# An attention and expert kernel whose prologue stores and loads the first group of heads by itself

## Chip, cores and metric

One core of a Trainium2 chip. The metric is the device time of one execution in microseconds (us); the times before are the median of 3 runs.

## The reference, cut to what matters

```python
# x: 4 sequences of 1024 tokens, 128 channels; 16 heads of 8 channels
x = x + layernorm(attn(layernorm(x)))     # causal attention, q and k rotated by position (RoPE)
x = x + layernorm(ffn(layernorm(x)))      # attention without a mask or rotation, then 8 experts, one per token

q, k, v = split(x @ W_qkv + b_qkv)
q = rotate(q, cos, sin); k = rotate(k, cos, sin)
p = softmax(q k^T / sqrt(8) + causal)     # per head
out = (p v) @ W_proj + b_proj
```

## The kernel before

The attention runs as eight **jobs**: layer 1 for the four sequences (causal), then layer 2 for the four. A job is cut into four **groups** of four heads (G = 4, HG = 4), and one group of one job is a **period** u. In a period TensorE forms the scores of 128 keys by 512 queries per head, ScalarE takes the exponential, and TensorE multiplies by the values; for the period after it, TensorE forms the scores once more only so that VectorE can take each query's maximum (L555, L786). The negated maxima are split in three bf16 parts, turned by TensorE and brought by DMA (the item "turn", L483) into extra rows of the query stack, where they are added by the matmul itself.

Queries and keys are kept as three bf16 parts each (`cut`, L396 to L403: "sum" finishes the rotation, pieces "0" to "3" make the parts). A score is a product over a **stack** of 9 part pairs by 8 channels, 72 rows (K3, Q3). [...] Two heads of a group lie in rows 0 to 71 of a stack, two in rows 56 to 127 (e = 0 and 1).

Everything is in an order written ahead: `plan()` makes a list of ticks, each engine walks it and takes the items that are its own, and `first_items()` is the part before the first period. All DMAs but the experts' are issued by one queue, SP's, in that order. So SP does for the first job: the loads of inputs and constants, six stores of q, six of k, load 0, load 1, the turns of period 0. Semaphores: `s_load` and `s_init` count all constant loads and all small preparations, and TensorE, ScalarE, VectorE and GpSimd wait for all of them before their first item. `split_done` tells SP that the parts of q or k are ready, `cut_out` that stores have landed, `stack_in` that a period's stacks are in, `rows_in` that a turn's rows are.

```python
                        sp.wait_ge(cut_out["q"], CUT_OUT * (n + 1))
                        sp.wait_ge(cut_out["k"], CUT_OUT * (n + 1))
```

With these two waits (L469, L470) load 0 of a job starts when all twelve stores of the job have landed. In the first job q is cut by VectorE and ScalarE, k by GpSimd, which also does the "sum" of k.

Of the kernel before, what the change touches and what calls it, by code (L numbers as in the profile page):

```python
# [7 lines left out]
F32 = mybir.dt.float32  # L8
BF16 = mybir.dt.bfloat16
# [6 lines left out]
P = 128  # L16
# [12 lines left out]
INIT_ROWS = 2  # L29
INIT_ALL = 15  # L30
# [8 lines left out]
CUT_OUT = 16 * 2 * NPART  # L39
STACK_IN = 16 * 4  # L40
# [17 lines left out]
STACK_ROWS = (slice(0, STACK), slice(P - STACK, P))  # L58
# [49 lines left out]
def prep_items(n):  # L108
# [14 lines left out]
    for name, start in (("q", 0.95), ("k", 1.4)):  # L123
# [3 lines left out]
        out.append((1, {"q": 0.5, "k": 0.93}[name], ("out", n, name)))  # L127
# [95 lines left out]
def build_kernel(nc, x, consts, tables, biases, masks, w1, b1, w2, b2, key_rows, no_token, before, token_ids, out):  # L223
# [6 lines left out]
    q_d = scratch("q_scratch", [2, 2, TERMS, P // 2, T], BF16)  # L230
    k_d = scratch("k_scratch", [2, 2, TERMS, P // 2, T], BF16)
# [8 lines left out]
    with ExitStack() as whole:  # L240
# [26 lines left out]

        s_load = sem("s_load")
        s_rows = sem("s_rows")
        s_masks = sem("s_masks")  # L270
        s_init = sem("s_init")
        s_zero = sem("s_zero")
        s_tokens = [sem(f"s_tokens{b}") for b in range(B)]
# [12 lines left out]
        rope_cut, parts_cast = sem("rope_cut"), sem("parts_cast")  # L286
# [43 lines left out]
        idb = sb("idb", [P, P], BF16, att)  # L330
        MASKS = sb("MASKS", [P, 2, P], BF16, att)
# [10 lines left out]
        loads = [(CONST[:], consts), (BIAS[:], biases.unsqueeze(0).to_broadcast([P, 6 * C + E]))]  # L342
        for e in range(2):
            half = slice(64 * e, 64 * e + 64)
            loads += [(ROT[half], tables.rearrange("(d e r) a t -> e d r (a t)", d=D, e=2)[e]),
                      (COLP[half], consts.rearrange("(d e r) w -> e d r w", d=D, e=2)
                       [e][:, :, P + len(WEIGHTS) * C:P + len(WEIGHTS) * C + 10]),
                      (BV[:, e:e + 1], biases[2 * e * C:(2 * e + 1) * C].unsqueeze(1))]
# [80 lines left out]
        def at_first(it):  # L429

            return it[0] == "cut" and it[1] == 0 and it[2] == "q"
# [902 lines left out]
```

## Time and profile before

| what | value |
|---|---|
| median of 3 runs | 1685.8 us (1684.86 to 1686.85) |
| the profiled execution, its time | 1686.67 us |
| its span, first to last instruction | 1684.5 us |
| TensorE busy (matmul) | 1448.1 us, 86% of the span |
| VectorE, ScalarE, GpSimd busy | 69%, 59%, 28% |
| mean granted TensorE clock | 0.938 of 2.4 GHz |
| DMA queue of SP | 148.61 MB, 31.3% of 16 engines' time |

The time of an execution is its span and about 2 us around it. A busy share over the whole span says little here, since the program has a prologue, 32 periods and an expert part with different limits; the views further down look at stretches. In the tables of windows "us" is the length, then come the busy times of PE (TensorE), PEld (its weight loads), DVE (VectorE), ACT (ScalarE) and POOL (GpSimd) with instruction counts, the granted clock, the busy share of the core's 16 DMA engines, and what they moved.

### The profile page before, as it was taken

Reading aid. Unit: us, or ns where it says so; the run is one execution under the profiler, and the core shown is the slowest. Engines: PE = TensorE matmul, PEld = TensorE weight load, DVE = VectorE, ACT = ScalarE, POOL = GpSimd, SP = SyncE. Lnnn points to the kernel's source line nnn. Section 1 sums busy time; section 2 is a strip of 40 time slices with the busy share of each in tenths; the row PEclk is TensorE's granted clock in tenths of the full one; section 3 lists DMA queues with packets and bytes.
Section 4 is the critical chain, followed back from the end, with each engine's and each line's share of the span. In section 5 each row is a group of like instructions: output and inputs, shape, how many; then the busy total and the mean of one; then the engine's idle time right before and its main releaser. Section 6 shows DMA issues by size and latency. Waiting matters only on the chain. (4 is left out here: it accounts for less than half of the span.)

```text
span 1684.5 us, 26068 instructions
## 1 busy us (share of the span) xinstructions
PE 1448.1 (86%) x9456; PEld 541.8 (32%) x9456; DVE 1166.7 (69%) x1764; ACT 989.0 (59%) x2151; POOL 478.2 (28%) x677
## 2 busy tenths in 40 slices
PE   3069999999999898999899999999999999520997
PEld 1013333333433332222222222222222222120997
DVE  4166776677677678978788788888888885030665
ACT  0015665666566565677677777767777777400443
POOL 2205102522340522241204313013210003035566
PEclk9559999999999999999999999999999999855999
DMA  2610712623352272216112432126322201249331
GB/s 69 164 40 15 188 45 66 172 74 97 94 132 68 68 195 82 72 32 159 54 54 69 124 98 67 43 85 198 124 85 79 68 14 39 54 138 304 103 89 47
DMA packets 83672, 158.65 MB, mean 94 GB/s; under 512 B 13079, under 2 KB 42010, under 8 KB 83260
## 3 DMA queue, kind: packets, MB, share of 16 engines
q1 hardware_dynamic: 80220, 148.61, 31.3%
q0 software_dynamic: 3328, 8.41, 1.4%
q8 instruction: 74, 1.21, 0.3%
q14 instruction: 50, 0.41, 0.1%
HBM read 84.36 MB, written 80.25 MB: 98 GB/s over the span
## 5 line engine op out<-in xcount | busy, mean ns | idle before, releaser
L786 DVE TENSOR_REDUCE NM<-slot 128x2 f32<-128x1024 f32 (+3 forms) x896 | 956.8, 1107 | 275.4 <-PE slot L555 138.9
L747 ACT ACTIVATE PT<-stb 128x512 f32<-128x512 f32 (+3 forms) x1792 | 879.0, 554 | 386.4 <-PE stb L656 238.9
L656 PE MATMUL stb<-Q,K 75*128 75x512 bf16 (+6 forms) x1792 | 530.5, 364 | 11.7 <-ACT PT L747 6.4
L627 PE MATMUL OB<-PT,VG 128*32 128x512 f32 (+3 forms) x3584 | 441.1, 564 | 1.0 <-ACT PT L747 0.7
L555 PE MATMUL slot<-K,Q 64*128 64x512 bf16 (+3 forms) x1792 | 334.9, 371 | 78.0 <-DMA Q<-q_scratch 39.6
L656 PEld LDWEIGHTS stb<-Q,K 75*128 75x128 bf16 (+1 forms) x1792 | 146.0, 97 | 401.3 <-ACT PT L747 273.7
L555 PEld LDWEIGHTS slot<-K,Q 64*128 64x128 bf16 x1792 | 86.2, 93 | 411.4 <-issue 190.4
L892 POOL TENSOR_SCALAR NMP<-NM 128x16 bf16<-128x16 f32 x64 | 13.0, 204 | 717.5 <-DVE NM L793 467.3
L662 PE MATMUL stb<-MASKS,idb 128*128 128x128 bf16 x512 | 103.4, 221 | 0.0
L627 PEld LDWEIGHTS OB<-PT,VG 128*32 128x32 f32 x3584 | 70.9, 108 | 85.8 <-ACT PT L747 48.5
L1234 ACT ACTIVATE MID<-pH,WS 128x128 f32<-128x128 f32 x160 | 45.8, 368 | 62.0 <-PE pH L1259 62.0
L1259 PE MATMUL pH<-XTS,WS 128*128 128x128 f32 x320 | 81.2, 398 | 0.0
L1259 PEld LDWEIGHTS pH<-XTS,WS 128*128 128x128 f32 x320 | 77.7, 327 | 0.2 <-ACT XTS L1225 0.2
L562 PE MATMUL slot<-MASKS,idb 128*128 128x128 bf16 x512 | 75.3, 230 | 0.0
L698 ACT COPY NMT<-slot 48x128 bf16<-48x128 bf16 x64 | 16.5, 257 | 87.4 <-PE slot L570 87.3
L1157 DVE COPY WS<-W 128x1156 f32 x40 | 29.8, 745 | 48.9 <-issue 48.9
L1248 PE MATMUL pX<-CONST,XS 128*128 128x128 f32 x40 | 11.5, 286 | 56.9 <-DMA XS<-sorted_scratch 56.9
L921 POOL TENSOR_SCALAR bnr<-bn 128x8 f32<-128x8 f32 x20 | 5.0, 252 | 168.7 <-DVE bn L813 168.7
L662 PEld LDWEIGHTS stb<-MASKS,idb 128*128 128x128 bf16 x512 | 50.7, 99 | 6.2 <-issue 4.3
L1225 ACT COPY XTS<-pX 128x128 f32<-128x128 f32 x40 | 11.2, 281 | 69.4 <-PE pX L1248 69.4
L586 PE MATMUL slot<-XT,WP 128*128 128x512 f32 x96 | 47.4, 622 | 4.2 <-ACT XT L707 2.5
L1211 POOL DMA_INDIRECT out_dram<-YS,XS x40 | 48.0, 1200 | 8.0 <-issue 8.0
(120 smaller groups left out, 962.8 us busy)
## 6 DMA issues: line engine op xcount, KB each, us to landing
q_scratch<-partsq SPq DMA_DIRECT2D x48, 384.0 KB, 7.1
k_scratch<-partsk SPq DMA_DIRECT2D x48, 384.0 KB, 6.5
K<-k_scratch SPq DMA_DIRECT2D x64, 288.0 KB
Q<-q_scratch SPq DMA_DIRECT2D x64, 288.0 KB
heads_scratch<-OT SPq DMA_DIRECT2D x64, 256.0 KB, 6.7
sorted_scratch<-in_no_token SPq DMA_DIRECT2D x8, 962.5 KB
XS<-sorted_scratch SPq DMA_DIRECT2D x40, 192.5 KB, 2.4
Q<-NMT SPq DMA_DIRECT2D x256, 3.0 KB
```

What stands on the lines that cost most here:

```text
L555: last = nc.tensor.matmul(slot(it)[:, e * HALF:e * HALF + keys], Q3[PAIR_ROWS[e], u % BUFS, e, i * T + qt * P:i * T + (qt + 1) * P], K3[PA ...
L562: last = nc.tensor.matmul(slot(it)[:, at:at + P], idb[:], mask_q, start=False, stop=True, skip_group_check=True)
L586: last = nc.tensor.matmul(o[:, c:c + HALF], w, XT[:, c:c + HALF], start=True, stop=True)
L627: last = nc.tensor.matmul(OB[32 * j:32 * j + 32, off:HALF], VG[:, n % 2, kt, h, :], PT[:, m % 2, j, off:HALF], start=first, stop=last_of, ...
L656: last = nc.tensor.matmul(o[:, off:HALF], K3[SCORE_ROWS[e], u % BUFS, e, i * T + kt * P:i * T + (kt + 1) * P], Q3[SCORE_ROWS[e], u % BUFS, ...
L662: last = nc.tensor.matmul(o[:, off:off + P], idb[:], mask_k, start=False, stop=True, skip_group_check=True)
L747: nc.scalar.activation(PT[:, m % 2, j, off:HALF], stb[:, k % 3, off:HALF], ACT.Exp, scale=SCALE).then_inc(exp_done, 1)
L786: emptied(nc.vector.tensor_reduce(top_of[:, i::2, qt % 4], slot(it)[:].rearrange("p (e k) -> p e k", e=2)[:, :, 0:keys], AX.X, ALU.max, ne ...
L1157: nc.vector.tensor_copy(WS[:, u % DEEP, :], W[:, bass.ds(experts[u], 1), :].rearrange("p o w -> p (o w)"))\
L1211: nc.gpsimd.indirect_dma_start(out=out_rows, out_offset=bass.IndirectOffsetOnAxis(ap=XS[:, u, 3 * C:].bitcast(U32), axis=0), in_=YS[:, u, ...
L1234: last = nc.scalar.activation(MID[:, u % 2, f * P:(f + 1) * P], pH[:, u % 2, f * P:(f + 1) * P], ACT.Relu, bias=WS[:, u % DEEP, at:at + 1])
L1259: last = nc.tensor.matmul(pH[:, u % 2, f * P:(f + 1) * P], w_f, XTS[:, u % 2, :], start=True, stop=True)
```

## The change

1. **Layout.** The 128 channels of q and k lie on partitions group by group: partition = 32 g + 16 e + 2 d + i, where it was 64 e + 8 d + (2 g + i). The scratch tensors get a dimension for the group. A store takes the 32 partitions of one group (one item "out" per group, 24 stores in a job instead of 12, of half the size); a stack is loaded by three DMAs instead of two (72, 64 and 8 rows), since the order of the parts in rows 56 to 127 is changed. Tables, biases and weights are brought in that layout: 16 small loads where there were 4, and 12 copies of half a weight matrix instead of 6 of a whole one.
2. **Order of the prologue.** After the parts of k and of q, SP stores group 0 alone, loads period 0's stacks, then stores groups 1 to 3, then issues load 1 and the turns of period 0. The keys are projected and rotated before the queries, and VectorE does the "sum" of k.
3. **Signals.** `s_load` and `s_init` are parted: `s_const` (the weights), `s_turned` (the copies of weights), `s_small`, `s_ones`, `s_bvb`, and `s_load` for the small loads, for which VectorE waits only at the first rotation. The normalisation of the input no longer waits for them; the zeroing of K3 and Q3 and GpSimd's preparations stand behind it, and ScalarE begins with a copy of one column (`first_use`).

```diff
 def first_items():
-    out = [("stats", n, "n1"), ("norm", n, "n1"), ("side", n, "xt"), ("side", n, "q"), ("side", n, "qs"),
-           ("side", n, "k"), ("side", n, "ks")]
-    for piece in CUTS:
+    out = [("stats", n, "n1"), ("norm", n, "n1"), ("side", n, "xt"), ("side", n, "k"), ("side", n, "ks"),
+           ("cut", n, "k", "sum"), ("side", n, "q"), ("side", n, "qs"), ("cut", n, "q", "sum")]
+    for piece in CUTS[1:]:
         out += [("cut", n, "q", piece), ("cut", n, "k", piece)]
-    return out + [("out", n, "q"), ("out", n, "k"), ("load", 0), ("side", n, "v"), ("side", 0, "bias"), ("load", 1)]
+    out += [("out", n, "k", 0), ("out", n, "q", 0), ("load", 0), ("side", n, "v"), ("side", 0, "bias")]
+    for g in range(1, G):
+        out += [("out", n, "k", g), ("out", n, "q", g)]
+    return out + [("load", 1)]
...
-        loads = [(CONST[:], consts), (BIAS[:], biases.unsqueeze(0).to_broadcast([P, 6 * C + E]))]
-        for e in range(2):
-            half = slice(64 * e, 64 * e + 64)
-            loads += [(ROT[half], tables.rearrange("(d e r) a t -> e d r (a t)", d=D, e=2)[e]),
...
+        for g in range(G):
+            for e in range(2):
+                mine = slice(32 * g + 16 * e, 32 * g + 16 * e + 16)
+                loads += [(ROT[mine], turning[g, e]), (COLP[mine], wide[g, e][:, :, at:at + 10])]
...
             def _(sp):
                 sp.dma_start(XIN[:], x_t[0]).then_inc(xin_in, 16)
+                sp.dma_start(CONST[:], consts).then_inc(s_const, 16)
...
-                        _, n, name = it
+                        _, n, name, g = it
                         sp.wait_ge(split_done[name], n + 1)
-                        for e in range(2):
-                            for j in range(NPART):
...
-                                src = parts[name][64 * e:64 * e + 64, j, :].unsqueeze(1).to_broadcast([64, NPART, T])
-                                sp.dma_start(dst.rearrange("m p t -> p m t"), src).then_inc(cut_out[name], 16)
+                        for j in range(NPART):
+                            dst = q_d[n % 2, g][3 * j:3 * j + 3] if name == "q" else k_d[n % 2, g][j::NPART]
+                            src = parts[name][32 * g:32 * g + 32, j, :].unsqueeze(1).to_broadcast([32, NPART, T])
+                            sp.dma_start(dst.rearrange("m p t -> p m t"), src).then_inc(cut_out[name], 16)
...
-                        sp.wait_ge(cut_out["q"], CUT_OUT * (n + 1))
-                        sp.wait_ge(cut_out["k"], CUT_OUT * (n + 1))
...
+                        for name in "qk":
+                            sp.wait_ge(cut_out[name], CUT_OUT if u == 0 else CUT_OUT * G * (n + 1))
+                        if u >= BUFS:
                             sp.wait_ge(av_done, steps_before[u - BUFS + 1])
                         for stack, rows_of in ((K3, k_d), (Q3, q_d)):
-                            for e in range(2):
-                                rv = rows_of[n % 2, e].rearrange("m (d r) t -> (m d) r t", d=D)[:, 2 * g:2 * g + 2]
-                                sp.dma_start(stack[STACK_ROWS[e], u % BUFS, e, :], rv.rearrange("r i t -> r (i t)"))\
-                                    .then_inc(stack_in[u % BUFS], 16)
+                            rv = rows_of[n % 2, g].rearrange("m (e d i) t -> e m d (i t)", e=2, d=D)
+                            sp.dma_start(stack[0:STACK, u % BUFS, 0, :], rv[0]).then_inc(stack_in[u % BUFS], 16)
+                            sp.dma_start(stack[64:P, u % BUFS, 1, :], rv[1, 0:TERMS - 1]).then_inc(stack_in[u % BUFS], 16)
+                            sp.dma_start(stack[64 - D:64, u % BUFS, 1, :], rv[1, TERMS - 1]).then_inc(stack_in[u % BUFS], 16)
...
-                act.wait_ge(s_load, 16 * len(loads))
-                act.wait_ge(s_init, INIT_ALL)
+                act.wait_ge(s_small, 2)
+                nc.scalar.copy(first_use[:], epsilon[:])
...
+                def turn_weights():
+                    dve.wait_ge(s_const, 16)
+                    nc.vector.tensor_copy(idb[:], idf).then_inc(s_turned, 1)
...
+                        if it == ("stats", 0, "n1"):
+                            turn_weights()
...
+                        if it == ("norm", 0, "n1"):
+                            nc.vector.memset(K3[0:64, :, 1, :], 0.0).then_inc(s_zero, 1)
+                            nc.vector.memset(Q3[0:64, :, 1, :], 0.0).then_inc(s_zero, 1)
+                            dve.wait_ge(s_load, 16 * len(loads))
...
+                        if it == ("stats", 0, "n1"):
+                            first_values()
```

The order of three places as the program has it. SP's queue around the first stores, before: q_scratch and k_scratch are the scratch tensors, K and Q the stacks, and `L483` the turn's rows.

```order
L462 DMA q_scratch<-partsq 64x3x1024 x6
L462 DMA k_scratch<-partsk 64x3x1024 x6
L475 DMA K<-k_scratch 72x2048 x2
L475 DMA Q<-q_scratch 72x2048 x2
L475 DMA K<-k_scratch 72x2048 x2
L475 DMA Q<-q_scratch 72x2048 x2
L483 DMA Q<-NMT 3x4x128 x8
```

The same place in the change:

```order
L468 DMA k_scratch<-partsk 32x3x1024 x3
L468 DMA q_scratch<-partsq 32x3x1024 x3
L478 DMA K<-k_scratch 72x1x2048
L479 DMA K<-k_scratch 64x1x2048
L480 DMA K<-k_scratch 8x2048
L478 DMA Q<-q_scratch 72x1x2048
L479 DMA Q<-q_scratch 64x1x2048
L480 DMA Q<-q_scratch 8x2048
L468 DMA k_scratch<-partsk 32x3x1024 x3
L468 DMA q_scratch<-partsq 32x3x1024 x3
```

Two more pairs of stores like the last two, load 1 and then the turn's rows come behind it. Load 0 has moved ahead of 18 of the 24 stores; the turns stay behind all of them and behind load 1. The form of the stack loads has changed from 72x2048 to 72x1x2048 and 64x1x2048.

SP's queue for the tables, before:

```order
L436 DMA XIN<-in_x 128x8x128
L438 DMA CONST<-in_consts 128x1506
L438 DMA BIAS<-in_biases 128x776
L438 DMA ROT<-in_tables 64x1x2048
L438 DMA COLP<-in_consts 64x1x10
L438 DMA BV<-in_biases 128x1
L438 DMA ROT<-in_tables 64x1x2048
```

There the table of the rotation, ROT, comes in two halves of the form 64x1x2048; in the change it comes in eight pieces of 16x1x2048, each with its COLP, and BIAS and BV behind them.

VectorE's first instructions in the change (T1k, T2k and T1q, T2q are the two products of a rotation, XH is the normalised input):

```order
L820 BN_STATS bn<-XIN 128x6 x8
L823 BN_AGGR bn<-bn 128x2 x8
L779 CAST idb<-CONST 128x128
L784 COPY WP<-CONST 128x4x16 x12
L833 TENSOR_SCALAR XH<-XIN,bn,bnr 128x128 x8
L838 MEMSET K 64x3x1024
L839 MEMSET Q 64x3x1024
L877 SCALAR_TENSOR_TENSOR T1k<-slot,COLP,ROT 128x1024
L877 SCALAR_TENSOR_TENSOR T2k<-slot,COLP,ROT 128x1024
L406 TENSOR_TENSOR T1k<-T1k,T2k 128x1024
L877 SCALAR_TENSOR_TENSOR T1q<-slot,COLP,ROT 128x1024
```

Before, the two MEMSETs, the CAST and six whole COPYs stood ahead of the BN_STATS, T1q and T2q ahead of T1k and T2k, and the "sum" of the keys on GpSimd.

## Rows read from the trace of the kernel before

**Rows 1.** Windows of the program; us, busy by engine, PEclk, DMA share, GB/s
```profile
0.00:95.60 95.60, 19.35 (x77) 9.55 (x78) 29.36 (x52) 5.55 (x6) 20.25 (x21) 0.73 0.41 104
...
170.00:700.00 530.00, 504.64 (x3986) 189.87 (x3985) 384.83 (x507) 333.62 (x783) 148.52 (x227) 0.99 0.38 102
```

**Rows 2.** Timeline 49 to 96 us; start, duration, engine line op [idle before <-releaser]
```profile
49.38 8.57 SPq L462 DMA_DIRECT2D q_scratch<-partsq  x6
...
73.41 0.73 SPq L475 DMA_DIRECT2D K<-k_scratch  x2
...
81.26 0.29 PE L555 MATMUL slot<-K,Q 64*128 64x128 bf16 x2 [39.60 <-DMA Q<-q_scratch]
...
91.22 3.17 SPq L483 DMA_DIRECT2D Q<-NMT  x4
...
95.62 0.59 PE L656 MATMUL stb<-Q,K 75*128 75x512 bf16 x1 [4.72 <-DMA Q<-NMT]
```

**Rows 3.** Timeline 0 to 35 us, from the loads to the first rotation
```profile
1.50 2.62 DVE L770 MEMSET K<- 64x3072 uint32 x1 [0.60 <-issue]
...
18.04 0.23 DVE L773 CAST idb<-CONST 128x128 bf16<-128x128 f32 x1 [10.72 <-DMA BV<-in_biases]
...
18.18 1.09 DVE L775 COPY WP<-CONST 128x128 f32<-128x128 f32 x6
...
19.31 1.64 DVE L810 BATCH_NORM_STATS2 bn<-XIN 128x6 f32<-128x128 f32 x8
...
23.87 2.13 DVE L821 TENSOR_SCALAR XH<-XIN,bn,bnr 128x128 f32<-128x128 f32 x8 [2.24 <-POOL bnr L922]
...
28.20 1.28 ACT L707 ACT_TABLE_LOAD   x1 [28.20 <-PE slot L581]
...
34.32 1.28 DVE L862 SCALAR_TENSOR_TENSOR T1q<-slot,COLP,ROT 128x1024 f32<-128x1024 f32 x1 [8.31 <-PE slot L586]
```

**Rows 4.** Timeline 39 to 53 us, rotation and cutting of the first job
```profile
39.47 1.28 DVE L862 SCALAR_TENSOR_TENSOR T2k<-slot,COLP,ROT 128x1024 f32<-128x1024 f32 x1 [0.43 <-PE slot L586]
...
40.67 1.22 DVE L396 TENSOR_TENSOR T1q<-T1q,T2q 128x1024 f32<-128x1024 f32 x1
...
42.99 2.17 DVE L400 TENSOR_TENSOR T1q<-T1q,partsq 128x1024 f32<-128x1024 f32 x1 [1.11 <-ACT partsq L398]
...
44.17 1.90 POOL L892 TENSOR_SCALAR partsk<-T1k 128x1024 bf16<-128x1024 f32 x1
...
46.15 2.12 POOL L400 TENSOR_TENSOR T1k<-T1k,partsk 128x1024 f32<-128x1024 f32 x1
...
46.28 3.08 DVE L403 TENSOR_TENSOR partsq<-T1q,partsq 128x1024 bf16<-128x1024 f32 x1 [1.11 <-ACT partsq L402]
```

**Rows 5.** Timeline, and DMA issues of 0 to 48 us with KB and time to landing
```profile
0.74 0.45 SPq L436 DMA_DIRECT2D XIN<-in_x  x1
...
XIN<-in_x SPq DMA_DIRECT2D x1, 512.0 KB, 4.2
```

**Rows 6.** Windows of the prologue's transfers
```profile
8.00:16.00 8.00, 0.00 (x0) 0.00 (x0) 0.00 (x0) 0.00 (x0) 0.00 (x0) 1.00 0.54 115
...
51.00:73.00 22.00, 0.00 (x0) 0.00 (x0) 0.00 (x0) 0.00 (x0) 1.46 (x1) 0.50 0.92 212
...
75.00:85.00 10.00, 3.59 (x20) 1.19 (x20) 2.79 (x4) 0.00 (x0) 0.00 (x0) 0.50 0.75 227
...
62.00:63.00 1.00, 0.00 (x0) 0.00 (x0) 0.00 (x0) 0.00 (x0) 0.00 (x0) 0.50 0.96 297
```

**Rows 7.** Timeline and windows at a later store, 305 to 331 us
```profile
322.99 3.04 SPq L483 DMA_DIRECT2D Q<-NMT  x4
...
330.07 0.38 PE L656 MATMUL stb<-Q,K 75*128 75x512 bf16 x1
...
305.00:325.00 20.00, 19.71 (x167) 7.37 (x170) 15.41 (x17) 13.20 (x32) 9.05 (x9) 1.00 0.91 258
...
325.00:327.00 2.00, 2.00 (x22) 0.77 (x14) 0.76 (x3) 1.41 (x5) 0.53 (x1) 1.00 0.08 22
```

More of the change, by code:

```diff
@@ L38 @@
 CLEARS = 8
-CUT_OUT = 16 * 2 * NPART
-STACK_IN = 16 * 4
+CUT_OUT = 16 * NPART
+STACK_IN = 16 * 6
 ROWS_IN = 16 * HG
@@ L126, in prep_items @@
             out.append((int(place), place % 1, ("cut", n, name, piece)))
-        out.append((1, {"q": 0.5, "k": 0.93}[name], ("out", n, name)))
+        for g in range(G):
+            out.append((1, {"q": 0.5, "k": 0.93}[name], ("out", n, name, g)))
     return out
@@ L330, in build_kernel @@
         idb = sb("idb", [P, P], BF16, att)
+        first_use = sb("first_use", [P, 1], F32, att)
         MASKS = sb("MASKS", [P, 2, P], BF16, att)
@@ L340, in build_kernel @@
         OB = att.enter_context(nc.psum_tensor("OB", [P, HALF], F32))
-        loads = [(CONST[:], consts), (BIAS[:], biases.unsqueeze(0).to_broadcast([P, 6 * C + E]))]
-        for e in range(2):
-            half = slice(64 * e, 64 * e + 64)
-            loads += [(ROT[half], tables.rearrange("(d e r) a t -> e d r (a t)", d=D, e=2)[e]),
-                      (COLP[half], consts.rearrange("(d e r) w -> e d r w", d=D, e=2)
-                       [e][:, :, P + len(WEIGHTS) * C:P + len(WEIGHTS) * C + 10]),
-                      (BV[:, e:e + 1], biases[2 * e * C:(2 * e + 1) * C].unsqueeze(1))]
+        wide = consts.rearrange("(d e g i) w -> g e d i w", d=D, e=2, g=G)
+        turning = tables.rearrange("(d e g i) a t -> g e d i (a t)", d=D, e=2, g=G)
+        at = P + len(WEIGHTS) * C
+        loads = []
+        for g in range(G):
+            for e in range(2):
+                mine = slice(32 * g + 16 * e, 32 * g + 16 * e + 16)
+                loads += [(ROT[mine], turning[g, e]), (COLP[mine], wide[g, e][:, :, at:at + 10])]
+        loads += [(BIAS[:], biases.unsqueeze(0).to_broadcast([P, 6 * C + E]))]
+        loads += [(BV[:, m:m + 1], biases[2 * m * C:(2 * m + 1) * C].unsqueeze(1)) for m in range(2)]
         ones_rows = key_rows[MROW - STACK:KROWS - STACK]
@@ L429, in at_first @@
         def at_first(it):
-            return it[0] == "cut" and it[1] == 0 and it[2] == "q"
+            return it[0] == "cut" and it[1] == 0 and (it[2] == "q" or it[3] == "sum")
         with nc.Block() as block:
@@ L630, in weigh @@
                     last.then_inc(av_done, 1)
-                pe.wait_ge(s_load, 16 * len(loads))
-                pe.wait_ge(s_init, INIT_ALL)
                 before = None
@@ L892, in rounded, with first_values @@
                     return nc.gpsimd.tensor_scalar(dst, src, 1.0, 0.0, ALU.mult, ALU.add)
-                for n in range(2):
-                    nc.gpsimd.memset(VG[:, n, :, :, D:D + 1], 1.0).then_inc(s_init, 1)
-                    nc.gpsimd.memset(VG[:, n, :, :, D + 1:32], 0.0).then_inc(s_init, 1)
-                pool.wait_ge(s_load, 16 * len(loads))
-                for m in range(2):
-                    nc.gpsimd.tensor_copy(BVB[:, m, :], BV[:, m:m + 1].to_broadcast([P, C])).then_inc(s_init, 1)
-                pool.wait_ge(s_init, INIT_ALL)
+                def first_values():
+                    for n in range(2):
+                        nc.gpsimd.memset(VG[:, n, :, :, D:D + 1], 1.0).then_inc(s_ones, 1)
+                        nc.gpsimd.memset(VG[:, n, :, :, D + 1:32], 0.0).then_inc(s_ones, 1)
+                    pool.wait_ge(s_load, 16 * len(loads))
+                    for m in range(2):
+                        nc.gpsimd.tensor_copy(BVB[:, m, :], BV[:, m:m + 1].to_broadcast([P, C])).then_inc(s_bvb, 1)
+                pool.wait_ge(s_small, 2)
                 for it in items:
@@ L939, in _ @@
                         elif piece == "0":
+                            if n == 0:
+                                pool.wait_ge(k_rotated, 1)
                             if layer == 2:
```

57 lines of the change are left out of this document (27 added, 30 removed).

## The prediction

> **What bounds the kernel now.** I read the windows of the whole program first, to see which stretches have room. From 170 to 700 us TensorE is busy for 504.6 of 530 us [rows 1]: periods follow each other without a gap and nothing in them waits for DMA, so there the change can only do harm. The first 95.6 us hold 19.35 us of matmul [rows 1]. That is the stretch at stake: all after it hangs on the first period's first step, at 95.62 us [rows 2], and a shift of this step moves the end by as much.
>
> Next the timeline of that stretch, asking at each step what ended the wait before it. VectorE, with the zeroing done, sits idle 10.72 us until the last small load (BV) has landed, at 18.04 us [rows 3]. Then comes a chain without slack: statistics, normalisation, transpose, a table load of 1.28 us on ScalarE, projections, first rotation at 34.32 [rows 3]. The cutting of q ends at 49.36 [rows 4], that of k some 3 us later. SP stores from 49.38, and load 0 goes out at 73.41, when all stores have landed; TensorE waits 39.60 us for these stacks and starts at 81.26. The turn's rows are issued at 91.22, 9.96 us after the first score, and the first step follows 4.40 us behind [rows 2].
>
> **The change part by part.** I work out when the first step comes, against the profiled execution (1686.67 us; its 0.87 us over the median is left as it is).
>
> *Up to the first rotation.* XIN is issued at 0.74 and lands 4.2 us later [rows 5], at 4.9. From the first statistic to the last normalised tile the old chain took 26.00 - 19.31 = 6.7 us [rows 3], with GpSimd's 2.24 us in it, during which VectorE idled. The idb cast and 12 half copies stand in this gap now: six whole ones took 1.09 us [rows 3], so 1.3 to 2.4 us for all, between half the price and the whole price of an instruction; they cost 0.2 us at most, if the weights are there by 7 us. XH is ready at about 11.9. From there to the first rotation was 34.32 - 26.00 = 8.32 us; ScalarE's first_use takes the 1.28 us table load out of the path, so 7.0 us remain: 18.9. Beside it VectorE must zero K and Q, 2.62 us each and 0.6 us of gap before each [rows 3], to 18.3, and the small loads must have landed, at 18.04 before. These bring the same bytes, so I leave that moment and allow 2 us more. The three end within 1 us of each other; each is the next to be late if the others shrink. First rotation: **18.9 instead of 34.32**.
>
> *Up to the cut parts.* Rotations follow at (39.47 - 34.32) / 3 = 1.72 us, and a "sum" takes 1.22 us on VectorE [rows 4]. The sum of k is done 1.72 + 1.28 + 1.22 = 4.2 us after the first rotation, at 23.1, and GpSimd needs 8.3 us for its four pieces, two of 1.90 and two of 2.12 us with 0.08 between [rows 4]: k is cut at 31.4. For q, VectorE ends T2q at about 25.8. Its two-input instructions took 1.22 us when they came first, but 2.17 and 3.08 us beside such instructions of GpSimd, the latter ending 1.1 us after its neighbour [rows 4]. So the sum of q ends at 28.3, piece 1 at 32.5, piece 3 at 34.8, with 1.11 us for each cast of ScalarE between [rows 4]. Without such waits it would be 31.7; I take 34.8, since both long rows show the wait. That is 15.9 us from the first rotation, against 15.04 before.
>
> *Store and load of group 0.* Twelve stores of 384 KB, 4.72 MB, took 24.0 us from issue to load 0 [rows 2]; at 212 GB/s [rows 6] 22.3 of them are transfer and 1.8 the rest. Group 0 of k goes out while q is still being cut; the three stores of q, 0.59 MB, need 2.8 + 1.8 us: load 0 at 39.4. A period's stacks are 1.18 MB. Before, this took 7.85 us [rows 2], of which 5.2 us are transfer at 227 GB/s [rows 6]. In the change the load has another form (72x1x2048 and 64x1x2048, the outer step being a part pair). Its nearest row is the transfer of ROT, of the form 64x1x2048: from 8 to 16 us, which is mostly this table, 115 GB/s moved with 0.54 of the DMA engines' time, where the old stack loads moved 227 with 0.75 [rows 6]. I take 115: 10.3 us, and the first score comes at 39.4 + 2.7 + 10.3 = **52.4 instead of 81.26**. With 227 it would be 47.3.
>
> The Trainium skill ("DMA: Bandwidth & Descriptors", section "Why a DMA increments its semaphore by 16 and not by 1") states that a copy runs on the largest number of engines, up to 16, that divides the outermost sizes of both its sides: an estimate of 12 for the old stack loads and 8 or 9 for the new, 8 for ROT. The shares of 0.75 and 0.54 agree with 12 and 8 of 16. By its 27 GiB/s for an engine, 8 of them would bring a period's stacks in an estimated 5.1 us, which is the first rival's time; the 115 GB/s of ROT speak against that figure here.
>
> *The wait that takes the place.* The turn's rows are ready 10 us after the first score, at 62.4, and then SP is not free: ahead of them are 18 stores (3.54 MB), which go through the queue behind load 0, and load 1, which waits for all of them. From 39.4: 0.9 us to the first byte, 10.3 load 0, 3.54 MB at 212 GB/s 16.7, 0.9 until SP sees them landed (68.2), 0.9 and 10.3 for load 1, and 1.2 us for the rows behind it, as from the end of the old turn's issue (94.39) to the step [rows 2]. First step: **80.6 instead of 95.62, 15.0 us earlier**. So 29 us at the first score shrink to 15 at the first step. The granted clock is 0.50 (1.2 GHz) in these windows before [rows 6] and I expect it so again.
>
> *Later jobs.* Bytes stay, SP issues twice as many stores of half the size. At four places a burst of q stores stands in a causal period ahead of a turn. In the one shown, rows are issued at 322.99 and needed at 330.07: 7.08 us, where the first turn needed 4.40, so 2.7 us are spare; the transfers ahead of them have just drained (share 0.91 before 325, 0.08 after) [rows 7]. A load that takes 5.1 us longer shortly ahead of the stores makes the queue drain at about 330.1 and the rows land near 331.3: 1.2 us late, at three places. The fourth, the first burst, has no transfers of residuals beside it, and I count it at nothing. **+3.6 us**; the ends are 0, if the stores go ahead on the engines that the load leaves free, and 3 x 3.7 = 11 us, if only half of the 2.7 us is to be had. Elsewhere stacks are loaded more than half a period ahead, so 5 us are hidden.
>
> *The sum:* -15.0 + 3.6 = -11.4. 1686.67 becomes 1675.3, and the median 1685.8 becomes **1674.4 us**.
>
> **The rivals.** *The stack loads keep their 227 GB/s.* For it: the same bytes in the same 4 KB rows. Against: the form, and ROT's row. Loads 0 and 1 give 5.1 us each and the later delays go: 1685.8 - 15.0 - 10.2 = 1660.6.
>
> *Later turns eat the gain.* If the drained queue is 5 us late at three places and 2 at the fourth, some 13 us go: 1684, no difference to be measured. For it: little is spare [rows 7]. Against: load and stores overlap on different engines.
>
> *The small loads still gate.* 16 pieces for 4, and VectorE waits for the last. If they land at 25 rather than 18, the rotation comes at 25: 1680.5.
>
> *Slower: stores of 32 partitions move at half the rate.* Place: every store. For it: from 51 to 73 us stores of 64 partitions ran at 212 GB/s, and 297 were reached around 62, where the upper partitions' stores follow the lower's [rows 6]; so the partitions touched do limit the rate. At 106 GB/s the prologue takes 19.5 us longer, and each burst of q (2.36 MB, 11.1 us) as much again; with the load's 5.1 us and less the spare, some 12 us at four places: 1685.8 - 15.0 + 19.5 + 48 = 1738. It decides below some 175 GB/s, where the prologue's 4 us and the bursts' 2 to 3 us each have used up the gain. Against: twice the partitions within one half would have to matter as the halves do, and no row shows that.
>
> The Trainium skill ("SBUF — State Buffer", section "Door 1: The DMA port swizzle") states that partitions 0 to 31 reach the same 8 ports as 0 to 63, with 189 against 196 GB/s measured at 1 MiB. By this the rival falls; no run here shows 32 partitions yet.
>
> **How the numbers follow.** Forecast 0.50; loads as fast as before 0.25; small loads late 0.08; gain eaten 0.10; slower 0.07. Within 0.2%, 3.4 us, is what this measurement can hardly tell from no change. Faster by more: 0.50 + 0.25 + 0.08 = 0.83; same 0.10; slower 0.07. The range goes from the fast loads, 1660, to a prologue 2 us late with 11 us of stalls, 1684: it leaves out the slower case, half of the same, and a little below.
>
> **What would show it.** Right: first rotation near 19, q cut near 35, first score near 52, first step near 81 with TensorE waiting for the turn's rows, 115 GB/s while only a load runs, waits of 1 to 2 us before the first step of a period after a burst. Wrong: a first score at 47 (fast loads), a rotation beyond 21 (small loads), windows of stores well below 200 GB/s, or a first step that is no earlier than 90.

## The result, and the profile after

The changed kernel takes 1670.7 us (median of 4 runs, 1667.0 to 1673.03) beside 1686.32 us of the kernel before on the same chip: ratio 0.9902, with a 95% interval of 0.9878 to 0.9927. It is faster by 15.6 us; 11.4 were forecast. The profiled execution is the shortest of the four, 1667.0 us, with a span of 1664.9. Its first step comes at 78.01 us instead of 95.62 [rows 2], 17.6 us earlier.

Windows of the kernel after: the stretch up to the first step, and the 530 us that stood in [rows 1], moved by the 18 us by which the work now lies earlier.

```profile
0.00:78.00 78.00, 19.49 (x77) 9.42 (x78) 35.38 (x59) 5.75 (x7) 16.18 (x20) 0.74 0.49 128
152.00:682.00 530.00, 503.93 (x3989) 189.47 (x3988) 385.42 (x507) 334.12 (x785) 148.86 (x227) 0.99 0.39 103
```

TensorE's work in the first stretch is what it was (19.49 us beside 19.35), in a shorter stretch. In the later one it is busy for 503.93 us of 530 where it was 504.64: nothing was lost there. Then the timeline of the kernel after, from the input to the first step (start, duration, engine line operation, in brackets the idle time before and what ended it). The two lines K<-k_scratch are the first of the six pieces of load 0 and of load 1: a load reads a period's stacks back from the scratch tensors in DRAM, where SP's stores have put the parts.

```profile
4.99 1.65 DVE L820 BATCH_NORM_STATS2 bn<-XIN 128x6 f32<-128x128 f32 x8 [4.08 <-DMA XIN<-in_x]
...
7.34 1.32 DVE L784 COPY WP<-CONST 128x64 f32<-128x64 f32 x12
...
9.63 7.07 DVE L833 TENSOR_SCALAR XH<-XIN,bn,bnr 128x128 f32<-128x128 f32 x8 [0.97 <-POOL bnr L939]
...
9.73 2.59 POOL L912 MEMSET VG<- 128x2944 f32 x1
...
12.43 2.58 POOL L912 MEMSET VG<- 128x2944 f32 x1
...
17.28 2.62 DVE L838 MEMSET K<- 64x3072 uint32 x1 [0.58 <-issue]
18.23 0.52 POOL L915 COPY BVB<-BV 128x128 f32<-128x128 f32 x2 [3.22 <-DMA BV<-in_biases]
...
20.49 2.62 DVE L839 MEMSET Q<- 64x3072 uint32 x1 [0.59 <-issue]
...
23.50 1.28 DVE L877 SCALAR_TENSOR_TENSOR T1k<-slot,COLP,ROT 128x1024 f32<-128x1024 f32 x1 [0.40 <-PE slot L594]
...
33.22 3.07 DVE L410 TENSOR_TENSOR T1q<-T1q,partsq 128x1024 f32<-128x1024 f32 x1 [1.11 <-ACT partsq L408]
...
37.40 1.23 DVE L413 TENSOR_TENSOR partsq<-T1q,partsq 128x1024 bf16<-128x1024 f32 x1 [1.11 <-ACT partsq L412]
...
38.65 1.25 SPq L468 DMA_DIRECT2D q_scratch<-partsq  x3
42.91 0.86 SPq L478 DMA_DIRECT2D K<-k_scratch  x1
...
54.23 0.29 PE L559 MATMUL slot<-K,Q 64*128 64x128 bf16 x2 [22.81 <-DMA Q<-q_scratch]
...
63.91 0.26 ACT L707 COPY NMT<-slot 48x128 bf16<-48x128 bf16 x1 [25.63 <-PE slot L574]
66.93 0.78 SPq L478 DMA_DIRECT2D K<-k_scratch  x1
...
70.90 3.08 SPq L487 DMA_DIRECT2D Q<-NMT  x4
...
78.01 0.58 PE L665 MATMUL stb<-Q,K 75*128 75x512 bf16 x1 [14.14 <-DMA Q<-NMT]
```

Read it from the end. TensorE waited 14.14 us for the turn's rows. They were ready on ScalarE at 64.17 (63.91 and 0.26), but SP had load 1 ahead of them and came to them at 70.90. That is the wait that the prediction put in the place of the old one. Further up stands a line nobody expected: the eight normalisations, 2.13 us before [rows 3], take 7.07. GpSimd's two memsets of VG, which stood in the first 6.2 us of the kernel before, now stand beside them. The kernel before:

```profile
0.90 2.60 POOL L896 MEMSET VG<- 128x2944 f32 x1
...
3.61 2.59 POOL L896 MEMSET VG<- 128x2944 f32 x1
```

### The profile page after: what moved, and what is told of

Read it like the earlier page. It is cut to its first block and busy times, and to the rows that moved or that the text cites. A ratio compares the mean times of both kernels' runs of the same rounds, so it can differ in the third digit from the quotient of the medians.

```text
span 1664.9 us, 26247 instructions
## 1 busy us (share of the span) xinstructions
PE 1445.8 (87%) x9456; PEld 541.6 (33%) x9456; DVE 1173.0 (70%) x1771; ACT 988.7 (59%) x2152; POOL 479.3 (29%) x676
```

## The experiments

Nine kernels, each made from the changed one by one edit or by the edits of earlier experiments together. The table has the places of each trace where the chain can be followed (us), and the times against the kernel before on the same chip (1686.3 to 1687.9 us).

| kernel | first rotation | load 0 | first score | turn issued | first step | median time | ratio, 95% interval |
|---|---|---|---|---|---|---|---|
| before | 34.32 | 73.41 | 81.26 | 91.22 | 95.62 | 1686.3 | 1 |
| the change | 23.50 | 42.91 | 54.23 | 70.90 | 78.01 | 1670.70 | 0.9902, 0.9878 to 0.9927 |
| one signal | 35.17 | 54.85 | 66.34 | 82.96 | 90.08 | 1682.42 | 0.9967, 0.9953 to 0.9981 |
| all stored first | 23.70 | 60.70 | 72.87 | 82.83 | 87.15 | 1679.78 | 0.9963, 0.9951 to 0.9976 |
| memsets first | 18.50 | 37.93 | 48.78 | 65.93 | 73.29 | 1665.31 | 0.9874, 0.9856 to 0.9891 |
| turn before load 1 | 24.14 | 43.56 | 54.49 | 64.78 | 69.10 | 1661.18 | 0.9843, 0.9827 to 0.9859 |
| both of these | 18.71 | 38.83 | 48.96 | 59.84 | 64.36 | 1655.48 | 0.9813, 0.9799 to 0.9827 |
| load in the old form | 23.77 | 43.54 | 51.83 | 66.40 | 72.91 | 1663.81 | 0.9857, 0.9842 to 0.9872 |
| all three | 18.55 | 39.26 | 47.06 | 57.44 | 61.87 | 1651.73 | 0.9786, 0.9773 to 0.9799 |
| queries first | 23.74 | 50.15 | 60.93 | 77.56 | 86.24 | 1678.08 | 0.9940, 0.9925 to 0.9955 |
| queries first, their stores too | 23.48 | 45.92 | 56.47 | 73.69 | 82.24 | 1672.23 | 0.9917, 0.9901 to 0.9934 |

Over all eleven the time follows the first step: the median less the first step lies between 1589.9 and 1592.7 us, while the first step itself ranges over 33.8.

### One signal for all small loads

VectorE, ScalarE and GpSimd wait again for every small load and every copy of weights before their first item, the zeroing and GpSimd's preparations stand ahead again, and ScalarE's early copy (first_use) is left out; layout and order of the stores stay.

```diff
-                act.wait_ge(s_small, 2)
-                nc.scalar.copy(first_use[:], epsilon[:])
+                act.wait_ge(s_load, 16 * len(loads))
+                act.wait_ge(s_turned, WEIGHTS_TURNED)
+                act.wait_ge(s_bvb, 2)
...
+                nc.vector.memset(K3[0:64, :, 1, :], 0.0).then_inc(s_zero, 1)
+                nc.vector.memset(Q3[0:64, :, 1, :], 0.0).then_inc(s_zero, 1)
+                dve.wait_ge(s_load, 16 * len(loads))
+                turn_weights()
+                dve.wait_ge(s_bvb, 2)
...
+                first_values()
                 pool.wait_ge(s_small, 2)
+                pool.wait_ge(s_turned, WEIGHTS_TURNED)
```

> The changed kernel with the parted signals undone: every engine waits again for all small loads and preparations, zeroing and GpSimd's memsets stand ahead, layout and order of stores stay. Theory (the gain is two separate pieces, the earlier start and the smaller first store): the first rotation goes back from 23.5 to about 34.3 us, everything behind it keeps its distance, so the first step moves from 78.0 to about 88.8 and the time from 1670.7 to about 1681. Rival (the first step is set by the transfers, not by the start): first step within 3 us of 78.0, time about 1672.

The first rotation ended its wait at 35.17 and the first step came at 90.08. Without the parted signals 5.5 of the 17.6 us are left. The timeline of this kernel shows the normalisation late, but at its old price. From its end to the first rotation it is 8.30 us here and 6.80 in the change, so the early copy on ScalarE does what it was put there for:

```profile
24.73 2.14 DVE L837 TENSOR_SCALAR XH<-XIN,bn,bnr 128x128 f32<-128x128 f32 x8 [2.27 <-POOL bnr L941]
```

### All groups stored before load 0

The parted signals stay, and load 0 waits for all 24 stores.

```diff
-    out += [("out", n, "k", 0), ("out", n, "q", 0), ("load", 0), ("side", n, "v"), ("side", 0, "bias")]
-    for g in range(1, G):
+    for g in range(G):
         out += [("out", n, "k", g), ("out", n, "q", g)]
-    return out + [("load", 1)]
+    return out + [("load", 0), ("side", n, "v"), ("side", 0, "bias"), ("load", 1)]
...
-                            sp.wait_ge(cut_out[name], CUT_OUT if u == 0 else CUT_OUT * G * (n + 1))
+                            sp.wait_ge(cut_out[name], CUT_OUT * G * (n + 1))
```

> The changed kernel with all 24 stores of the first job ahead of load 0 again; signals, layout and keys first stay. Theory: q is cut at 38.6 as in the changed kernel, load 0 goes out some 24 us later, at about 62.7, first score about 73, the turn 10 us later with SP free, first step about 87.3 instead of 78.0, time about 1680. Rival (the same bytes pass the queue before the turn's rows in either order, so the order is worth little): first step 78 to 80, time 1671 to 1673.

First step at 87.15: without the early store and load of group 0 the change gives 8.5 us. The two runs alone give 5.5 and 8.5, which is 3.6 less than the 17.6 of the change. The new form of the load would account for that, since it costs some 4 us in each of them and would be counted twice: here, with no stores beside it, the first score comes 12.17 us after load 0, where it was 7.85 [rows 2]. Load 0 and load 1 lie back to back in the following window of this kernel, and move 137 GB/s with 0.55 of the DMA engines' time.

```profile
62.00:71.00 9.00, 0.00 (x0) 0.00 (x0) 0.00 (x0) 0.00 (x0) 0.00 (x0) 0.50 0.55 137
```

### GpSimd's memsets of VG first

```diff
+                for n in range(2):
+                    nc.gpsimd.memset(VG[:, n, :, :, D:D + 1], 1.0).then_inc(s_ones, 1)
+                    nc.gpsimd.memset(VG[:, n, :, :, D + 1:32], 0.0).then_inc(s_ones, 1)
+
                 def first_values():
-                    for n in range(2):
-                        nc.gpsimd.memset(VG[:, n, :, :, D:D + 1], 1.0).then_inc(s_ones, 1)
-                        nc.gpsimd.memset(VG[:, n, :, :, D + 1:32], 0.0).then_inc(s_ones, 1)
```

> The changed kernel with GpSimd's four memsets of VG moved to the start of its program, where it idles until 7 us. Theory (the eight TENSOR_SCALARs of the first normalisation were held up by these memsets): the group goes from 7.07 back to about 2.1 us, the first rotation from 23.5 to about 18.9, the first step to about 73.4, time about 1666. Rival (they were slow because the loads were landing in SBUF at that moment): the group stays at 5 to 7 us and the time at 1671. Second rival: the small loads, landed at 18.1, hold the rotation beyond 19.5.

Timeline of this kernel: the memset is done before VectorE normalises, XH takes 2.14 us again, and the rotation comes at 18.50, within half a microsecond of the 18.9 forecast.

```profile
3.61 2.60 POOL L911 MEMSET VG<- 128x2944 f32 x1
...
9.44 2.14 DVE L833 TENSOR_SCALAR XH<-XIN,bn,bnr 128x128 f32<-128x128 f32 x8 [0.86 <-POOL bnr L940]
...
18.50 1.28 DVE L877 SCALAR_TENSOR_TENSOR T1k<-slot,COLP,ROT 128x1024 f32<-128x1024 f32 x1 [0.52 <-PE slot L594]
...
73.29 0.58 PE L665 MATMUL stb<-Q,K 75*128 75x512 bf16 x1 [14.86 <-DMA Q<-NMT]
```

So the hold-up is theirs: 5.0 us at the rotation and 4.7 at the first step. The three things that the prediction saw ending together do so here: the zeroing ends at 17.99, GpSimd has the last small load at 18.18, and the products are there at 18.50.

### The turn ahead of load 1

```diff
-    return out + [("load", 1)]
+    return out
...
-    ticks += [(None, [it]) for it in first + [turn]]
+    ticks += [(None, [it]) for it in first + [turn, ("load", 1)]]
```

> The changed kernel with load 1 issued behind period 0's first turn instead of ahead of it. Theory (the turn's rows wait for load 1, which itself waits for all stores): rows go out at about 64, when they are ready, and the first step comes at 68 to 69 instead of 78.0; load 1 lands near 78, before period 1's maxima want it some 20 us after the first step; time about 1661. Rival (the backlog of the stores holds the rows as long): first step at 75 or later, time 1668 or more. Second rival: load 1 is then late and the maxima of period 1 wait, so the gain at the first step is given back by 100 us.

The turn is issued 0.35 us after its rows are ready, and the first step follows at 69.10, 8.9 us earlier than in the change:

```profile
64.17 0.26 ACT L707 COPY NMT<-slot 48x128 bf16<-48x128 bf16 x1 [25.25 <-PE slot L574]
...
64.78 3.09 SPq L487 DMA_DIRECT2D Q<-NMT  x4
67.98 0.84 SPq L478 DMA_DIRECT2D K<-k_scratch  x1
...
69.10 0.59 PE L665 MATMUL stb<-Q,K 75*128 75x512 bf16 x1 [4.97 <-DMA Q<-NMT]
```

The 0.35 us are SP's, which is through the last store's issue only at 64.74. Load 1 goes out 1.05 us later than in the change, TensorE waits for none of its stacks in this trace, and the time is 9.5 us shorter, so load 1 gives nothing back. The same run shows the hold-up at another place. The constants landed some 1.2 us later here, so that VectorE was still copying weights when GpSimd began its memsets. Now the copies pay, and the normalisation behind them runs at its usual price:

```profile
8.55 6.63 DVE L784 COPY WP<-CONST 128x64 f32<-128x64 f32 x12
...
9.58 2.59 POOL L912 MEMSET VG<- 128x2944 f32 x1
...
12.29 2.58 POOL L912 MEMSET VG<- 128x2944 f32 x1
...
15.11 2.13 DVE L833 TENSOR_SCALAR XH<-XIN,bn,bnr 128x128 f32<-128x128 f32 x8
```

### Both of these

The edits of the last two runs together.

```diff
+                    nc.gpsimd.memset(VG[:, n, :, :, D:D + 1], 1.0).then_inc(s_ones, 1)
+                    nc.gpsimd.memset(VG[:, n, :, :, D + 1:32], 0.0).then_inc(s_ones, 1)
...
+    ticks += [(None, [it]) for it in first + [turn, ("load", 1)]]
```

> GpSimd's memsets of VG stand at the start of its program, and load 1 is issued behind the first turn. Theory: the two act on different parts of the way to the first step, so their gains add: the first rotation ends at about 18.5, load 0 is issued at about 38, the first score comes at about 49, and the first step at about 64 (73.3 with the memsets moved alone, less the 8.9 that the order of load 1 gave alone); the time is 1656. Rival: the two gains overlap, because with load 1 out of the way the turn waits for the stores ahead of it or for the probabilities; then the first step stays at 67 or later and the time at 1659 or more.

First step 64.36, time 1655.48: the gains add, 4.7 + 8.9 = 13.6 us in the two runs and 13.65 here. That the sum comes out so closely is partly chance: the turn's rows are ready at 58.89 in this trace, and SP, through the stores at 59.81, issues them at 59.84, so that 0.95 us of the rival's wait are in it.

### The load in the form of before

The partitions of a group are in the order 4 d + 2 e + i (channel of the head, side, third) and no longer 16 e + 2 d + i. A stack is then again two loads of 72 rows of 2048 elements, the constants come in four pieces of 32 partitions, and the weights are copied whole again, in six copies.

```diff
-        wide = consts.rearrange("(d e g i) w -> g e d i w", d=D, e=2, g=G)
+        wide = consts.rearrange("(x g i) w -> g x i w", x=2 * D, g=G)
...
-                            rv = rows_of[n % 2, g].rearrange("m (e d i) t -> e m d (i t)", e=2, d=D)
-                            sp.dma_start(stack[0:STACK, u % BUFS, 0, :], rv[0]).then_inc(stack_in[u % BUFS], 16)
-                            sp.dma_start(stack[64:P, u % BUFS, 1, :], rv[1, 0:TERMS - 1]).then_inc(stack_in[u % BUFS], 16)
-                            sp.dma_start(stack[64 - D:64, u % BUFS, 1, :], rv[1, TERMS - 1]).then_inc(stack_in[u % BUFS], 16)
+                            for e in range(2):
+                                rv = rows_of[n % 2, g].rearrange("m (d r) t -> (m d) r t", d=D)[:, 2 * e:2 * e + 2]
+                                sp.dma_start(stack[STACK_ROWS[e], u % BUFS, e, :], rv.rearrange("r i t -> r (i t)"))\
+                                    .then_inc(stack_in[u % BUFS], 16)
```

> The channels stand on the partitions in the order group, channel of the head, side, third, so that a stack of one group and side is again one load of 72 partitions with rows of 2048 elements, two loads for each of K and Q instead of three, and the constants of rotation come in four pieces of 32 partitions; the parted signals and the first group's stores ahead of its load stay. Theory: what made the changed kernel's load longer is its form (SP's 4.1 us of issue for six small pieces, and the fewer DMA engines that take part); with the form of before the load takes 1.6 us of SP's time, moves at about 227 GB/s alone, the first score comes about 8 us after the issue of load 0 instead of 11.3, the first step at about 73.5 and the time is 1666. Rival: the load is longer because it runs beside the other groups' stores, whatever its form; then the first score still comes 11 us after the issue, the first step at 77 or later, and the time is 1669.5 or more.

The timeline of this kernel: four loads in 1.5 us of SP, and the first score 8.29 us after the first of them (11.32 in the change). The last line is a window of load 1.

```profile
43.54 0.72 SPq L480 DMA_DIRECT2D K<-k_scratch  x2
44.30 0.78 SPq L480 DMA_DIRECT2D Q<-q_scratch  x2
...
51.83 0.29 PE L560 MATMUL slot<-K,Q 64*128 64x128 bf16 x2 [19.80 <-DMA Q<-q_scratch]
...
72.91 0.59 PE L666 MATMUL stb<-Q,K 75*128 75x512 bf16 x1 [11.44 <-DMA Q<-NMT]
...
66.00:71.00 5.00, 0.00 (x0) 0.00 (x0) 0.00 (x0) 0.00 (x0) 0.00 (x0) 0.50 0.69 216
```

The first step comes 5.1 us earlier than in the change. Load 1, with the turn's rows behind it, moved 216 GB/s with 0.69 of the engines' time while it ran (66 to 71 us), near the 227 expected; in the change it was 158 with 0.52. SP's issue (4.1 to 1.5 us) and the pace of the transfer were changed together, so the run by itself doesn't tell their shares of the gain apart.

### All three

The edits of the last two runs together, three in all; one line each of two of them:

```diff
+    ticks += [(None, [it]) for it in first + [turn, ("load", 1)]]
...
+        wide = consts.rearrange("(x g i) w -> g x i w", x=2 * D, g=G)
```

> All three together: memsets of VG first on GpSimd, load 1 behind the first turn, and the stack loads in the form of before. Theory: the first step at 59 to 61 and the time 1652, as the gains lie on different pieces of one chain (the rotation, load 0, the turn's wait on SP). Rival: with load 0 faster the probabilities are there before SP is through its stores, so that the turn waits for them; the first step then stays at 63 or later, and the time at 1655 or more.

1651.73 us, the best of all kernels here, 2.1% below the kernel before. The first step, at 61.87, misses the 59 to 61 by 0.9 us: the turn's rows are ready at 57.00, but SP is through the stores only at 57.40. That is the rival's wait, 0.4 us long; a further gain at the load alone would now end in it. The other part of the miss is a rotation of q that came 1.3 us later than with the memsets moved alone (23.92 beside 22.60). TensorE's projections were longer at the slower of two paces: they load weights every 0.85 us at first and every 0.43 later, and the pace changes at 20.8 us here and at 18.2 there. A factor of two is that of the clock's two levels (1.2 and 2.4 GHz), and the trace's record of the granted clock begins at these moments, with 1.00; what was granted ahead of them isn't recorded, and why it came later here is shown by no run.

```profile
54.56 2.84 SPq L469 DMA_DIRECT2D q_scratch<-partsq  x3
...
56.74 0.26 ACT L708 COPY NMT<-slot 48x128 bf16<-48x128 bf16 x1 [22.12 <-PE slot L575]
...
57.44 3.20 SPq L488 DMA_DIRECT2D Q<-NMT  x4
...
61.87 0.58 PE L666 MATMUL stb<-Q,K 75*128 75x512 bf16 x1 [5.16 <-DMA Q<-NMT]
```

### The queries first, and then their stores too

The queries are projected and rotated before the keys, and GpSimd does the "sum" of k again, as before the change.

```diff
-    out = [("stats", n, "n1"), ("norm", n, "n1"), ("side", n, "xt"), ("side", n, "k"), ("side", n, "ks"),
-           ("cut", n, "k", "sum"), ("side", n, "q"), ("side", n, "qs"), ("cut", n, "q", "sum")]
-    for piece in CUTS[1:]:
+    out = [("stats", n, "n1"), ("norm", n, "n1"), ("side", n, "xt"), ("side", n, "q"), ("side", n, "qs"),
+           ("side", n, "k"), ("side", n, "ks")]
+    for piece in CUTS:
...
-            return it[0] == "cut" and it[1] == 0 and (it[2] == "q" or it[3] == "sum")
+            return it[0] == "cut" and it[1] == 0 and it[2] == "q"
```

> The queries are projected, rotated, summed and cut ahead of the keys, as before the change; all else is the changed kernel's. Theory: the order of the two matters only by whose sum stands ahead of the last cut, and VectorE's cut of the stack that comes last then ends about 18 us after the first rotation instead of 15.1; load 0 is issued about 3 us later than 42.9, the first step comes at about 81 instead of 78.0, and the time is 1673.5. Rival: the order makes no difference to load 0, since the stores and the small loads set it; first step 78, time 1670.5.

A miss: 86.24 and 1678.08 where 81 and 1673.5 were expected. The last cut was the keys', on GpSimd, and ended at 42.83, 19.1 us after the first rotation. SP's list still had the keys' stores first, so that the queries' parts, ready at 39.72, waited for them and all six stores lay between the last cut and load 0:

```profile
40.71 2.12 POOL L413 TENSOR_TENSOR partsk<-T1k,partsk 128x1024 bf16<-128x1024 f32 x1
...
42.85 1.28 SPq L468 DMA_DIRECT2D k_scratch<-partsk  x3
...
44.18 2.88 SPq L468 DMA_DIRECT2D q_scratch<-partsq  x3
50.15 0.86 SPq L478 DMA_DIRECT2D K<-k_scratch  x1
```

One more run turned the two stores round:

```diff
-    out += [("out", n, "k", 0), ("out", n, "q", 0), ("load", 0), ("side", n, "v"), ("side", 0, "bias")]
+    out += [("out", n, "q", 0), ("out", n, "k", 0), ("load", 0), ("side", n, "v"), ("side", 0, "bias")]
```

> As the run with the queries first (first step 86.24, 1678.1), but SP stores the first group's queries ahead of its keys. In that run the keys' cut, now the last, ended 19.1 after the first rotation where the changed kernel's last cut ended 15.1 after it, and six stores instead of three lay between the last cut and load 0 (7.3 us instead of 4.3), because SP's list has the keys' stores first and they waited. Theory: these two make up the whole difference, so with the queries' stores put out while the keys are still being cut, load 0 is issued at about 47.1, the first step comes at about 83 and the time is 1675. Rival: the stores of the queries run no earlier to any use, since six stores of 32 partitions land together; then load 0 stays at 49.5 or later, the first step at 85.5 or later, and the time at 1677.5 or more.

Load 0 at 45.92, the first step at 82.24 and 1672.23, all somewhat earlier than the theory had them, and far from the rival: the order of the stores is worth 4.0 us at the first step. Some 1 us of that is none of the edit's, since the keys' rotation began 3.36 us after the queries' here and 4.37 in the run before; TensorE's pace changed at 23.2 us here and at 25.8 there. So the keys' turn to go first, with the "sum" of k on VectorE, is worth about 4.2 us at the first step in the traces; in the times (1672.23 and 1670.7, with intervals that overlap) it can't be told from nothing.

## Why the prediction came out right

The range and the sign held, and the mechanism is the one forecast. Four of its terms were mis-sized: the normalisation, the pace of the load, load and stores added one behind the other, and the later jobs. That the first step came out within 2.6 us is in part luck, since the forecast was 4.6 us too early at the first rotation and 7.2 us too late in what follows. By its own steps:

**Up to the first rotation: 18.9 forecast, 23.50 measured.** This step failed at "XH is ready at about 11.9": it was ready at 16.7. The step moved GpSimd's preparations behind the statistics and priced them by what waits for them, which is nothing early; it did not ask what works beside them. A tile's group in the trace of the kernel after gives the duration of the shortest, the middle and the longest of the eight normalisations, in ns:

```profile
L833 DVE TENSOR_SCALAR XH<-XIN,bn,bnr x8: 328/336/5470, 9.6 to 16.4; 128x128 f32<-128x128 f32 x8
```

Seven took 0.34 us, one took 5.47: it stood still through both memsets (2.59 and 2.58 us). The run with the memsets first shows the cause by taking it away, and the run with the turn ahead shows it at the copies of weights instead. The Trainium skill ("SBUF — State Buffer", section "Who interferes with whom") says that VectorE and GpSimd share one pair of ports as a lock held for a whole instruction, that a copy or a tensor_scalar of VectorE can be in a mode that wants it, and that the loser blocks fully instead of slowing down. The trace agrees: one instruction stops and the others keep their 0.34 us. The small loads were no bound: GpSimd saw the last of them at 18.23, near the old 18.04, and so the rival with late small loads fell. A rotation beyond 21 us was to be its sign; the sign came, and had another cause.

**Up to the cut parts: 15.9 us forecast, 15.1 measured** (38.63 less 23.50). Piece 1 took 3.07 us beside GpSimd's work, as the long row of [rows 4], and the last piece, by then alone, 1.23.

**Store and load of group 0.** From the cut of q to load 0, 4.6 forecast, 4.28 measured. From load 0 to the first score 13.0 forecast, 11.32 measured, and from load 0 to load 1 28.8 forecast, 24.02 measured. Two things failed here. ROT was the wrong row for the load: load 1 moves 158 GB/s with 0.52 of the DMA engines' time, where 115 were taken. And load and stores were added one behind the other, while they run beside each other at 236. The windows of the kernel after: stores of 32 partitions, load 0 beside stores, load 1.

```profile
40.00:42.00 2.00, 0.00 (x0) 0.00 (x0) 0.00 (x0) 0.00 (x0) 0.00 (x0) 0.50 0.95 197
...
47.00:54.00 7.00, 0.00 (x0) 0.00 (x0) 0.00 (x0) 0.00 (x0) 0.00 (x0) 0.50 0.94 236
...
69.00:76.00 7.00, 0.00 (x0) 0.00 (x0) 0.00 (x0) 0.00 (x0) 0.00 (x0) 0.50 0.52 158
```

For a given busy share the load moves as much as the old one, 158 / 0.52 = 304 GB/s beside 227 / 0.75 = 303 [rows 6] (with all groups stored first it is 137 / 0.55 = 249, so that pace isn't fixed either). The packets in the traces tell what the lower share is. In the change 8 to 11 packets are under way at any moment from 70 to 75 us, mostly 8 or 9; in the kernel before 10 to 15 from 75 to 84 us, mostly 12; with the load in the form of before, 12 is again the most frequent number. The count never falls below 8 in that stretch of the change, so it is not SP's issue that leaves the other engines without work there. The rival in which the load keeps 227 GB/s was wrong for this form, and near the mark for the form of before (216). The rule of the Trainium skill on the number of engines ("DMA: Bandwidth & Descriptors", section "Why a DMA increments its semaphore by 16 and not by 1") gives an estimate of 8 or 9 of 16 for the new form and 12 for the old. The shares and the packets of the traces agree with it, 0.52 and mostly 8 or 9 beside 0.75 and mostly 12; no run changes the number of engines alone. The stores of 32 partitions moved 197 GB/s, and 202 over the 18 us in which all groups are stored first (40 to 58 us of that run), against 212 with 64 [rows 6]: the slower rival needed less than 175 and fell.

**The wait that takes the place: 80.6 forecast, 78.01 measured.** The mechanism held step by step: rows ready 9.94 us after the first score (10 forecast), SP busy with the stores until 63.9 and then waiting for them to land, load 1 ahead of the turn. Along the chain the errors are +4.6 at the rotation, -0.8 and -0.3 up to load 0, -4.8 to load 1 and -1.3 behind it: together 2.6 us too late. The granted clock was 0.50 in the windows of this stretch, as forecast. The term that matters most for a reader is the order itself: the run with the turn ahead of load 1 shows that 8.9 us of the wait was only this order.

**Later jobs: +3.6 forecast, 0.2 in the profiled execution of the change, up to 2.8 in other runs.** At the place of [rows 7] the turn's rows are ready at 305.24, but SP is still issuing the twelve stores of q and comes to them at 308.13. TensorE's weight load waits 0.22 us for them, which is the only such wait in the whole trace behind the first step:

```profile
293.47 13.53 SPq L468 DMA_DIRECT2D q_scratch<-partsq  x12
...
304.98 0.26 ACT L707 COPY NMT<-slot 48x128 bf16<-48x128 bf16 x1 [1.39 <-PE slot L574]
...
308.13 3.15 SPq L487 DMA_DIRECT2D Q<-NMT  x4
...
312.55 0.10 PEld L665 LDWEIGHTS stb<-Q,K 75*128 75x128 bf16 x1 [0.22 <-DMA Q<-NMT]
```

The turn moved earlier by 14.86 us and the step by 17.52, so 2.66 of the 2.7 us that were spare are gone, as forecast. The last 1.2 us didn't come in this execution. In others of the same layout some of them did: in all seven experiments that kept the new form of the load, TensorE waits for the turn's rows again at one to three places, the three that were counted (near 310, 455 and 600 us, moving with the first step), for 0.8 to 2.8 us together. With the turn ahead of load 1 it is 1.40, 0.38 and 1.04 us, and the longest of all stands in the run with the memsets first:

```profile
304.61 0.10 PEld L665 LDWEIGHTS stb<-Q,K 75*128 75x128 bf16 x1 [1.40 <-DMA Q<-NMT]
...
452.49 0.10 PEld L665 LDWEIGHTS stb<-Q,K 75*128 75x128 bf16 x1 [1.71 <-DMA Q<-NMT]
```

In the two kernels with the load in the form of before, which issue just as many stores, no such wait stands in the trace; in the first of them the rows of this place are ready at 299.96 and issued at 299.98. So the runs bear the mechanism out: with the slower load the rows behind it are late, by way of an SP that is still busy with the stores. Its size, 1.2 us at every place, was too much. (The upper end of 3.7 at a place doesn't follow from the same count, in which half the spare would give 1.2 + 1.35 = 2.55.) The rival in which later turns eat some 13 us fell.

The sum: 17.6 us at the first step and next to nothing given back, where 15.0 and 3.6 were written. The medians differ by 15.6, the two profiled executions by 19.7. The four runs of the change are spread over 6 us. Their mean granted clock goes against the time, 0.943 and 0.941 in the two shorter ones, 0.938 and 0.939 in the two longer, but in the four of the last experiment it does not, so the cause of this spread is shown by no run here.

## What to carry to other kernels

When a preparation is moved out of a chain, look at what it will run beside at its new place, not only at who waits for it: a memset that nobody waited for cost 5 us on another engine. After a long wait is taken away, read the issue order of the queue that serves the next one: here a prefetch stood ahead of the rows that TensorE needed, and two lines of order were worth as much as half the change. Price a transfer whose layout changes by its own shape, its number of issues and the engines that take part, and let it overlap with its neighbours in the sum; a transfer of similar form but other source misled here, with 115 GB/s where 158 were measured.

## What the runs showed of the hardware

- A GpSimd memset, which reads nothing, stopped one VectorE instruction for 5.47 us, through two memsets in a row (with a short one of 0.30 us between): the waiting instruction was not let in between them. It hit a tensor_scalar and a copy in f32; VectorE's own memset took 2.62 us beside the same GpSimd memset in the kernel before [rows 3] and 2.62 without it in the kernel after.
- The same 1.18 MB of stacks in rows of 4 KB moved at 158 GB/s in three loads of 72, 64 and 8 rows (137 with all groups stored first, two periods' stacks in a row) and at 227 in two of 72 [rows 6], with 8 or 9 packets under way in the one case and mostly 12 in the other.
- ROT moved at 114 GB/s (9 to 14 us) in two pieces of 512 KB before. In the change SP issues one of its eight pieces of 128 KB every 1.44 us, which is 91 GB/s, and 97 were moved in the same window: there the issue is the bound. In four pieces of 256 KB, with other loads beside it, 217 GB/s were moved from 6 to 12 us. Why the two large pieces had a slower pace for their share of the engines (114 with 0.53) than the stacks (227 with 0.75) is open.
